# Normalised context columns from a transposed copy, scaled by GpSimd, in place of TensorE transposes; the first value row by DMA

### What does this kernel compute?

```python
lat = layer_norm(latents, ln_lat_g, ln_lat_b)            # 8 x 64 x 256
ctx = layer_norm(context, ln_ctx_g, ln_ctx_b)            # 8 x 1024 x 256
q = (lat @ Wq).reshape(b, n, 16, 64)
k, v = jnp.split(ctx @ Wkv, 2, axis=-1)                  # 16 heads of 64
k = apply_rope(k, cos, sin)
attn = softmax(clip(q @ k.T * 64 ** -0.5, -11, 11))
out = (attn @ v) @ Wo + bo
```

### Which lines change?

- Batches 1 to 7 are no longer transposed by TensorE. A transposed copy of the context (an input that the second layer already used) comes by DMA into `columns`. The means and reciprocal deviations of the rows are stored to DRAM, and loaded back spread over all partitions (`stat_rows`). GpSimd subtracts and multiplies in 8 steps of 128x512 for each batch. ScalarE and VectorE split `columns` into `zT`. Batch 0 is transposed as before.
- Rows are normalised on ScalarE (batches 1 to 7) and not on VectorE. Between its statistics and its normalisation, a batch's rows are loaded a second time, since `raw` holds another batch in the meantime.
- `z_hi` and `z_lo` have one buffer: each half is rewritten once the products that read it are done. `columns` and `stat_rows` take the place of the other.
- The first value row comes by DMA on every partition into rows of `mix` that aren't in use yet, is scaled by ScalarE, and VectorE subtracts it at slots 2, 3, 5 and 7 of unit 1. TensorE's products for it are gone.
- Five matmuls on the identity are put ahead of the two key-bias products of the start (`keep_clock`).

```diff
+    z_hi, z_lo = (z_place.take(f"z_{n}", [P, ST, D], F32R) for n in ("hi", "lo"))
...
+    first_row = mix[:, 0, 1].rearrange("p h n -> p (h n)")
...
+    COLUMNS_AT = ((0, 3), (0, 4), (0, 6), (1, 0))
+    SCALE_AT = ((1, 6), (1, 7), (0, 0), (0, 1), (0, 2), (0, 3), (0, 4), (0, 5))
+    FIRST_SCALE_AT = {2: (0, 1), 3: (2, 3), 4: (4,), 5: (5,), 6: (6,), 7: (7,)}
+    STATS_AT = {(0, 5): slice(0, 3), (0, 6): slice(3, 4), (0, 7): slice(4, 7), (1, 0): slice(7, 8)}
+    AGGREGATE_AT = (1, 1)
+    NORM_AT = {(1, 4): slice(0, 2), (1, 5): slice(2, 4), (1, 7): slice(4, 6), (0, 0): slice(6, 8)}
+    ROUND_AT = ((1, 6), (0, 2))
...
+        def load_columns(b):
+            if b > 1:
+                sp.wait_ge(zT_ready, 2 * KT * b)
+            sp.dma_start(columns[:], A["ctx_T"][b].rearrange("(k p) s -> p k s", p=P)).then_inc(columns_ready, 16)
+
+        def store_stats(b):
+            sp.wait_ge(ctx_work.rstd_ready, b + 1)
+            if b > 1:
+                sp.wait_ge(columns_ready, 32 * (b - 1))
+            for i, column in enumerate((ctx_mv[b % 2][:, :, 0], ctx_rstd[b % 2][:])):
+                sp.dma_start(stats_d[i].rearrange("(t p) -> p t", p=P), column, allow_slow_non_contiguous=True).then_inc(rows_stored, 16)
+                stores.append(16)
+
+        def spread_stats(b):
+            if b > 1:
+                sp.wait_ge(columns_scaled, 2 * KT * (b - 1))
+            sp.wait_ge(rows_stored, sum(stores))
+            sp.dma_start(stat_rows[:], stats_d.unsqueeze(0).to_broadcast([P, 2, S])).then_inc(columns_ready, 16)
+
         def load_context(b):
-            sp.wait_ge(z_split, 2 * b)
-            sp.wait_ge(z_turned, 2 * KT * b)
             sp.dma_start(raw, ctx_d[b]).then_inc(ctx_loaded, 16)
+
+        def load_ahead(u):
+            if u % 2 == 0 and u // 2 + 2 < B:
+                sp.wait_ge(z_split, u + 2)
+                load_context(u // 2 + 2)
+            elif u % 2 == 0 and u // 2 + 2 == B:
+                sp.wait_ge(z_split, u + 2)
+                load_context(B - 1)
+            elif u % 2 == 1 and u // 2 + 2 < B:
+                b = u // 2 + 2
+                sp.wait_ge(ctx_work.var_ready, b + 1)
+                load_context(b - 1)
+                store_stats(b)
+                load_columns(b)
+                spread_stats(b)
...
+        sp.wait_ge(ctx_work.var_ready, 2)
+        load_context(2)
+        g = COL_AT["L0_xattn_ln_ctx_g"]
+        sp.dma_start(first_row, A["wv"][0:1].to_broadcast([P, H * DH])).then_inc(row_loaded, 16)
+        sp.dma_start(first_gain[:], A["cols"][0:1, g:g + 1].to_broadcast([P, 1])).then_inc(row_loaded, 16)
...
+                step.link(nc.gpsimd.tensor_tensor(out=shift[:], in0=ctx_mv[b % 2][:, :, 0], in1=minus[:], op=ALU.mult))
+                last = nc.gpsimd.tensor_tensor(out=shift[:], in0=shift[:], in1=rstd[:], op=ALU.mult)
+            last.then_inc(ctx_work.rstd_ready, 1)
...
+        def scale_columns(b, n):
+            k, hf, scale = n // 2 % KT, n // (2 * KT), n % 2
+            piece = columns[:, k, hf * HS:(hf + 1) * HS]
+            if n == 0:
+                pool.wait_ge(columns_ready, 32 * b)
+            last = nc.gpsimd.tensor_tensor(out=piece, in0=piece, in1=stat_rows[:, scale, hf * HS:(hf + 1) * HS],
+                                           op=ALU.mult if scale else ALU.subtract)
+            if scale:
+                last.then_inc(columns_scaled, 1)
...
-            nc.scalar.copy(z_hi[b % 2][:, halves(hf), 1:], raw[:, halves(hf), 1:]).then_inc(z_rounded, 1)
...
+                act.wait_ge(mix_mm, (2 * b - 1) * ST + HALF * (hf + 1))
+            nc.scalar.copy(z_hi[:, halves(hf), 1:], raw[:, halves(hf), 1:]).then_inc(z_rounded, 1)
...
+        def context_norm(b, tiles):
+            act.wait_ge(ctx_work.rstd_ready, b + 1)
+            act.wait_ge(ctx_loaded, 16 * norm_load(b))
+            for t in range(ST)[tiles]:
+                last = nc.scalar.activation(raw[:, t, :], raw[:, t, :], ACT.Identity, bias=ctx_shift[b % 2][:, t:t + 1],
+                                            scale=ctx_rstd[b % 2][:, t:t + 1])
+                if t % (ST // 2) == ST // 2 - 1:
+                    last.then_inc(z_normed, 1)
...
+        def round_columns(b, hf, k):
+            act.wait_ge(columns_scaled, 2 * KT * (b - 1) + KT * hf + k + 1)
+            act.wait_ge(key_mm, (2 * b - 1) * ST + HALF * (hf + 1))
+            at = slice(hf * HS, (hf + 1) * HS)
+            nc.scalar.copy(zT[0][:, k, at], columns[:, k, at]).then_inc(zT_high, 1)
...
+        def fold_first_row(half, k):
+
+            if k == 0:
+                dve.wait_ge(row_ready, 1)
+            at = slice(512 * half, 512 * half + 512)
+            nc.vector.scalar_tensor_tensor(out=wv[:, k, at], in0=wv[:, k, at], scalar=c.col("L0_xattn_ln_ctx_g", k), in1=first_row[:, at],
+                                           op0=ALU.mult, op1=ALU.subtract).then_inc(wv_folded, 1)
...
-            nc.vector.tensor_tensor(out=zT[1][:, k, at], in0=turn_ps, in1=zT[0][:, k, at].bitcast(F32), op=ALU.subtract).then_inc(zT_ready, 1)
+            nc.vector.tensor_tensor(out=zT[1][:, k, at], in0=columns[:, k, at] if b else turn_ps, in1=zT[0][:, k, at].bitcast(F32), op=ALU.subtract).then_inc(zT_ready, 1)
...
+                if u == 1 and t in FOLD_AT:
+                    fold_first_row(FOLD_AT.index(t) // KT, FOLD_AT.index(t) % KT)
...
+                keep_clock(nc, tail_ps, ident, (3, 2)[i])
...
-                if group and t < ST - 1:
-                    turn_context(*group)
...
-                if (u, t) in ((0, 3), (0, 5)):
-                    spread_first_row(t // 2 - 1)
```

More of the change, by code:

```diff
@@ L279, in cross_attention_0 @@
     AHEAD = 2
-    NORM_AT = {5: slice(0, 2), 6: slice(2, 5), 7: slice(5, ST)}
-    TURN_AT = (2, 4, 6, 7)
     mem, small = c.mem, c.mem.small
     weights, p_place, outs = mem.of("weights"), mem.of("p"), mem.of("outT")
-    z0 = [weights.take(f"z0_{n}", [P, ST, D], F32R) for n in ("hi", "lo")]
+    columns = weights.take("columns", [P, KT, S])
+    stat_rows = weights.take("stat_rows", [P, 2, S])
     wk_hi = weights.take("wk_hi", [P, KT, H * DH], F32R)
@@ L291, in cross_attention_0 @@
     kcos = [weights.take(f"kcos{i}", [P, HS]) for i in range(2)]
-    z1_place = mem.of("z1")
-    z1 = [z1_place.take(f"z1_{n}", [P, ST, D], F32R) for n in ("hi", "lo")]
-    z_hi, z_lo = [z0[0], z1[0]], [z0[1], z1[1]]
+    z_place = mem.of("z1")
+    z_hi, z_lo = (z_place.take(f"z_{n}", [P, ST, D], F32R) for n in ("hi", "lo"))
     q = mem.of("q").take("q", [P, NPAIR, B, N])
@@ L304, in cross_attention_0 @@
     qblk = [outs.take(f"qblk{i}", [P, HALF, 2, N]) for i in range(2)]
-    first_row = outT[0:1].rearrange("p j r -> p (j r)")
+    first_row = mix[:, 0, 1].rearrange("p h n -> p (h n)")
+    first_gain = small.take("first_gain", [P, 1])
     raw = c.room[:].rearrange("p (t d) -> p t d", t=ST)
@@ L319, in cross_attention_0 @@
     ctx_work = NormWork(small, sem, "ctx", ST)
+    ctx_mv = [ctx_work.mv, small.take("ctx_mv1", [P, ST, 2])]
+    ctx_rstd = [ctx_work.rstd, small.take("ctx_rstd1", [P, ST])]
+    ctx_shift = [small.take(f"ctx_shift{i}", [P, ST]) for i in range(2)]
+    stats_d = nc.dram_tensor("stats_spread", (2, S), F32).ap()
+    minus = small.take("minus", [P, ST])
     keys_ps = [ps[:, 0, :], ps[:, 1, :]]
@@ L350, in halves, with columns_group, columns_steps, stats_load @@
         return slice(hf * (ST // 2), (hf + 1) * (ST // 2))
-    def turn_group(u, t):
-        b = u // 2 + 1
-        if b == B or u % 2 or t not in TURN_AT:
+    def columns_group(u, t):
+        b = (u + 2) // 2 if u % 2 == 0 else (u + 1) // 2
+        if b == B or (u % 2, t) not in COLUMNS_AT:
             return None
-        g = TURN_AT.index(t)
+        g = COLUMNS_AT.index((u % 2, t))
         return b, g // KT, g % KT
+    def columns_steps(u, t):
+        if u == 0:
+            return [(1, n) for n in FIRST_SCALE_AT.get(t, ())]
+        b = (u + 2) // 2 if u % 2 == 0 else (u + 3) // 2
+        return [(b, SCALE_AT.index((u % 2, t)))] if b < B and (u % 2, t) in SCALE_AT else []
+    def stats_load(b):
+        return 1 if b == 1 else 2 * (b - 1)
+    def norm_load(b):
+        return 2 * b + 1 if b < B - 1 else 2 * b
     def key_behind(u, t):
@@ L413, in spread_sums @@
                              sums_d[:, a, :].unsqueeze(0).to_broadcast([64, HALF, N])).then_inc(rden_spread, 16)
+        sp.wait_ge(z_split, 2)
+        sp.wait_ge(z_turned, 2 * KT)
         load_context(1)
[L416 to L420, removed]
+        load_columns(1)
+        store_stats(1)
+        spread_stats(1)
+        sp.wait_ge(ctx_work.var_ready, 2)
[3 more added lines that the diff above has]
+        sp.dma_start(first_gain[:], A["cols"][0:1, g:g + 1].to_broadcast([P, 1])).then_inc(row_loaded, 16)
+        for u in range(1, UNITS):
+            spread_sums(u - 1)
     def gpsimd(pool, step, beside):
@@ L427, in gpsimd @@
         step.link(nc.gpsimd.memset(ones[:], 1.0))
+        step.link(nc.gpsimd.memset(minus[:], -1.0))
```

(70 more changed lines are left out.)

68 lines of the change are left out of this document (32 added, 36 removed).

### Where does the old version spend its time?

One profiled execution on the slowest core, in us unless ns is written; L12 is line 12 of the kernel. 1 busy time (PEld: TensorE's weight loads), 2 busy tenths in 40 slices (PEclk: granted clock), 3 DMA queues, 4 the chain that ended last, 5 costly groups with the idle time before them and its releaser, 6 DMA issues.

```text
span 775.6 us, 11906 instructions; the slowest of 8 cores (755.9 to 775.6 us)
## 1 busy us (share of the span) xinstructions
PE 753.4 (97%) x4344; PEld 607.9 (78%) x4344; DVE 556.5 (72%) x1092; ACT 409.8 (53%) x721; POOL 224.6 (29%) x256
## 2 busy tenths in 40 slices
PE   8899999999999999999999999999999999999897
PEld 6578888888888888888888888888776466778844
DVE  4868888769787988987989998778556653334323
ACT  3757556665575677575667667567523313320331
POOL 2453253234333433432433433234610100001000
PEclk9988888888999999999999999999999999999999
DMA  8610010020002002002000200006079981999810
GB/s 227 184 35 1 15 41 7 1 62 8 1 9 54 8 2 62 8 1 62 1 8 7 56 8 7 2 8 163 8 213 304 293 265 59 257 272 298 274 62 3
DMA packets 56377, 65.10 MB, mean 84 GB/s; under 512 B 14760, under 2 KB 47992, under 8 KB 56320
## 3 DMA queue, kind: packets, MB, share of 16 engines
q1 hardware_dynamic: 56320, 64.36, 29.1%
HBM read 64.22 MB, written 0.10 MB: 83 GB/s over the span
## 4 chain that ended last, share of the span: by engine, by line
PE 79%; DVE 9%; issue 7%; ACT 2%; DMA 2%; POOL 1%; SPq 0%; POOLq 0%; DVEq 0%; ACTq 0%
PE ps L218 14%; PE ps L820 14%; PE ps L219 14%; PE ps L220 14%; PE ps L1712 4%; PE ps L1735 4%; PE ps L866 2%; PE ps L876 2%; PE ps L789 2%; DMA room<-in_ctx 2%; DVE ksin L622 1%; DVE kcos L620 1%; PE ps L797 1%; PE ps L162 1%; DVE room L603 1%
## 5 line engine op out<-in xcount | busy, mean ns | idle before, releaser
L453 POOL TENSOR_TENSOR keys<-kcos,ksin 128x512 f32<-128x512 f32 x128 | 163.9, 1280 | 317.6 <-DVE ksin L622 317.6
L522 ACT ACTIVATE p_hi<-clipped 128x512 fp32r<-128x512 f32 x128 | 81.2, 635 | 177.8 <-DVE clipped L631 177.8
L820 PEld LDWEIGHTS ps<-qblk,keys 128*128 128x128 f32 x1024 | 138.8, 199 | 13.6 <-DVE p_lo L639 2.0
L820 PE MATMUL ps<-qblk,keys 128*128 128x128 f32 x1024 | 142.0, 284 | 1.2 <-POOL keys L453 1.2
L631 DVE TENSOR_SCALAR clipped<-ps 128x512 f32<-128x512 f32 x128 | 87.7, 685 | 51.3 <-PE ps L820 49.8
L218 PE MATMUL ps<-zT_hi,wk_hi 128*128 128x512 f32 x256 | 116.1, 454 | 1.5 <-DVE zT_lo L655 1.2
L218 PE MATMUL ps<-p_hi,z_hi 128*128 128x512 f32 x256 | 104.2, 407 | 1.7 <-ACT mix L534 1.7
L219 PE MATMUL ps<-zT_lo,wk_hi 128*128 128x512 f32 x256 | 103.5, 404 | 0.0
L220 PE MATMUL ps<-zT_hi,wk_lo 128*128 128x512 f32 x256 | 103.4, 404 | 0.0
L220 PE MATMUL ps<-p_hi,z_lo 128*128 128x512 f32 x256 | 102.6, 401 | 0.0
L219 PE MATMUL ps<-p_lo,z_hi 128*128 128x512 f32 x256 | 102.4, 400 | 0.0
(11 more groups left out here) (333 smaller groups left out, 941.1 us busy)
## 6 DMA issues: line engine op xcount, KB each, us to landing
columns<-in_ctx_T SPq DMA_DIRECT2D x8, 1024.0 KB, 9.4
context<-in_ctx SPq DMA_DIRECT2D x8, 1024.0 KB, 13.2
e_up<-in_L_ffn_W SPq DMA_DIRECT2D x8, 1024.0 KB, 15.8
e_down<-in_L_ffn_W SPq DMA_DIRECT2D x8, 1024.0 KB, 16.6
room<-in_ctx SPq DMA_DIRECT2D x7, 1024.0 KB, 7.5
e_up<-in_L_ffn_w SPq DMA_DIRECT2D x8, 512.0 KB, 10.2
e_down<-in_L_ffn_w SPq DMA_DIRECT2D x8, 512.0 KB, 11.3
spiral_w<-in_L_attn_w SPq DMA_DIRECT2D x2, 1024.0 KB, 9.9
```

Source lines behind the costliest of these rows:

```text
L453: nc.gpsimd.tensor_tensor(out=keys[u % 2][:, t % HALF, (t // HALF) * HS:(t // HALF + 1) * HS], in0=kcos[t % 2][:], in1=ksin[t % 2][:], op= ...
L522: nc.scalar.activation(p_hi[n % NH][:], clipped[n % 2][:], ACT.Exp, scale=DH ** -0.5)
L820: last = nc.tensor.matmul(score_ps[t % 2][:, j * P:(j + 1) * P], keys[u % 2][:, j, t * P:(t + 1) * P], qblk[u % 2][:, j].rearrange("p a n ...
```

### How long did it take before?

| | before |
|---|---|
| median time, 3 runs | 774.65 us |
| profiled execution, its own time | 777.27 us |
| span of core 1 in it | 775.6 us |
| spans of cores 2 and 3 | 756.6, 755.9 us |
| mean granted clock, core 1 and core 2 | 0.958, 0.999 |
| TensorE matmul busy | 753.4 us (97%) |
| VectorE, ScalarE, GpSimd busy | 556.5, 409.8, 224.6 us |
| transposes of the context, L789 | 128 records, 20.4 us busy |
| normalising the context, L603 VectorE | 64, mean 590 ns |
| TensorE products of the first row, L850 | 4 records, 2.7 us busy |

### What was expected?

TensorE was taken to bound the first stage. Transposes (12.9 us), low-clock groups (about half a microsecond) and the first row (1 us) gave -14 us, ScalarE's wait +1: 774.65 - 14 + 1 = about 761.5 us, range 747 to 769.

### Faster or slower?

Slower: a run takes 23.0% more time than it did.

The changed kernel takes 953.81 us (median of 4 runs, 950.85 to 959.12) where the kernel before takes 774.69 us: a ratio of 1.230 (95% interval 1.223 to 1.237), 179 us slower. The profiled execution took 950.95 us; its slowest core is core 5 with 949.2 us. In some executions part of the cores is granted a lower clock and takes longer; the ratios leave out most of these executions but not all, and a variant with too few others has a time and no ratio.

A forecast was written before the change was run, and what follows sets the result against it.

The forecast's parts named there:

- the transposes cost 0.46 us a group: First stage, TensorE: a slot with four transposes takes 4.09 us, without 3.63; dropping 28 groups saves 12.9 us.
- the new chain of transfers: Odd units: second row load, 4-byte statistics stores, columns, statistics spread back, all wanted by GpSimd at slot 6.
- the strongest way to a slower kernel: Late transfers hold key additions, stopping TensorE 3 us in each of six batches: near 779.5 us; slower given 0.10.
- the rival's worst case: The late transfer chain in odd units: 18 us lost, ending near 779.5 us; slower given 0.10.
- only GpSimd would feel it: Odd units: the chain's transfers are all wanted by GpSimd at slot 6; TensorE stops only through held key additions.
- GpSimd holds its 56 steps: First stage: 56 steps of 1.28 us, 72 us in all; GpSimd has 15.57 of 35 us now, so it holds.
- ScalarE has room for the normalising: First stage: ScalarE gains VectorE's normalising with room to spare, at 22.87 of 35 us.
- VectorE only loses work: First stage: VectorE, next after TensorE with up to 32.99 of 35 us, loses the normalising; no size given.
- the first unit costs 1 us: Unit 0: ScalarE waits for scaled columns, scaling and rounding being one slot apart; 1 us lost.
- the clock could only help: Whole run: a core not lowered to 0.81 ends some 19 us earlier, which opens the range downwards.

### Why was the prediction wrong?

The prediction was 761.5 us, a gain of 13 us; the kernel took 953.8 us, 179 us more than before. The main cause is the store of the statistics: two transfers of 4 KB a batch that go out as 2048 pieces of 4 bytes. With them made dense (the shifts stored for the means) and nothing else changed the ratio to the kernel before fell from 1.230 to 1.068, and the time from 953.8 to 814.6 us; with nearly half of the pieces gone it was 1.149, or 875.5 us; and the same stores added to the kernel before, read by nobody, cost 51 us. Step by step:

- **That the transposes cost 0.46 us a group on TensorE, 12.9 us in all.** Right as a price: with a dense store, the rounding put back ahead of the key swap and the sums' transfers first, slots without a group take 3.63 us. It needed VectorE to have room in all slots, and it had not: two slots of the unit read took 4.10 and 5.66 us, and from the end of unit 1 to that of unit 13 that kernel took 384.9 us where the kernel before took 384.1.
- **That the new chain of transfers would cost nothing in the likely case, and 18 us in the worst.** This is the step that failed. It was named as the strongest way to a slower kernel, with the 4-byte pieces in it, and then sized at 3 us in each of six batches with no row for such a store. The landing of a store was never priced; in the trace the queue waits 109.2 us for it in five places, up to 26.4 us at once, and in the batch read the loads behind it move 16 to 27 GB/s until 24 us after its issue. By ratio the pieces cost 0.16 of 774.7, some 125 us (139 us by the two times), seven times the rival's worst case. The Trainium skill, "DMA: Bandwidth & Descriptors", section "Rules for kernel authors", says that a strided last dimension becomes one descriptor per element; the packet counts agree: 6272 packets under 512 bytes fewer, 896 in each of 7 batches, when the deviations alone went out in pieces of 32 bytes and not of 4.
- **That only GpSimd would feel it.** The prediction had the late transfers wanted by GpSimd alone. GpSimd did wait 105.3 us for the spread statistics. But the probability sums use the same queue behind the store, and VectorE, in program order, waited 73.9 us for them in four places, up to 25.0 us at once. That path was not in the prediction.
- **That GpSimd holds its 56 steps, and ScalarE has room for the normalising.** By busy time both are right: the steps took 75.0 us (88.0 us with the dense store, the rounding put back and the sums first, where some took 1.74 us beside a subtraction of VectorE), and ScalarE was busy for 441.4 of 949 us. Room is not order, though. The change also put ScalarE's rounding behind the swap of the slot's key, and VectorE waits for it right after its probabilities: 42.8 us for columns and 22.7 us for rows, where it waited 9.4 and 3.1. With the rounding put back ahead of the swap, and nothing else, the ratio fell from 1.230 to 1.174. The diff showed this order; the prediction never compared it with VectorE's.
- **That VectorE only loses work.** It lost the normalising of seven batches, but its subtraction of rounded columns now reads both operands from SBUF, and not one from PSUM: a mean of 1287 ns where it took 681, 691 at best and 1440 in the median. The Trainium skill, "GPSIMD Engine Reference", section "Key points", says that GpSimd shares its SBUF interfaces with VectorE, with contention for VectorE instructions with two SBUF inputs; the trace agrees: the three of these subtractions with no GpSimd instruction beside them took 0.69 us and the 25 others 0.86 to 1.52 us, while those with an operand in PSUM kept 0.67 to 0.69 us beside GpSimd too. No run measured what this costs in all.
- **That the first unit costs 1 us.** With the store dense, the rounding ahead of the swap and the sums' transfers first, the kernel is still 10 us late at the end of unit 1, where ScalarE waits 13.0 us for GpSimd's first steps.
- **That the clock could only help.** The reading that core clocks differ was right: beside the experiments the kernel before took 760 us, with nearly all cores at 0.99. But in the changed kernel the stalls brought the clock down: in them it fell to 0.50, and the work that came back met it there. The mean of core 5 is 0.857, where before the slowest had 0.959; part of this is stretches at 0.81 with TensorE busy all the time, which came before the change too.

The measured loss is not the sum of these, since they overlap: the store alone takes off 0.161 and the order alone 0.056 of the ratio; with both, and the sums first, 0.197 is gone and 0.033 left. Of what is left, 26 us, some 10 us are seen on cores at the same clock of 0.99; the rest goes with cores at a clock near 0.95, and whether the kernel brings that on is open.

### What carries over to other kernels?

Price a DMA by its pieces, not its bytes: look at whether the last dimension is dense on both sides (a strided tile in SBUF was enough to keep 1024 of 2048 pieces), and count what else waits on that queue. When an operation moves to another engine, lay the new program orders of both engines side by side; room in a window of 35 us says nothing about who waits for whom within a slot. And before crediting a gain on the fullest engine, ask whether the next one has room in the same slots, not on average.

### What did the runs show of the hardware that was not expected?

- Behind a store of 8 KB in 2048 pieces, a store of 2 KB on the same queue landed 21 us after its issue, in a time in which the DMA engines were 6% busy and moved 1 GB/s. In the changed kernel all packets of the pieces were sent within 6 us, and the loads behind them were slow until 24 us after the issue. All eight cores run the same stores; what one core alone would see, no run shows.
- The cost grew with the pieces: 2048, 1152 and 256 a batch gave ratios of 1.230, 1.149 and 1.068, and times of 953.8, 875.5 and 814.6 us. Between the last two, which have a kernel before of 760 us, 896 pieces a batch cost 61 us over seven batches.
- The same number of pieces cost more when they were scattered in DRAM than when only the SBUF side was strided: 902.7 against 875.5 us (one run against a median of six).
- A VectorE subtraction of 128x512 with both operands in SBUF took 0.69 us with no GpSimd instruction beside it and 0.86 to 1.52 us with one; with one operand in PSUM always 0.67 to 0.69 us. GpSimd's steps of 128x512 took 1.30 us in one slot without such a subtraction, and 1.74 us in the next that had one.
